# Row maxima turned by DMA, biases added in PSUM, variances by squares, narrow P blocks summed by GpSimd

## The diff under test

- The negated row maxima, in two fp16 halves, were transposed by TensorE and copied out of PSUM by ScalarE; now a transposing DMA turns them from SBUF to SBUF.
- The row biases of the output and the feed-forward projections were a fourth matmul of three bf16 rows; now VectorE adds them (float32) to the PSUM bank.
- The variance of these two products was taken by bn_stats and bn_aggr on VectorE; now ScalarE squares with an accumulator, and VectorE adds the epsilon term.
- The narrow P blocks (344 and 176 columns), which TensorE summed, are now added by GpSimd, two heads in one instruction; of the wide blocks, one per group in kinds 2 and 3 goes from GpSimd to TensorE.
- The factor of exp is read once to a register of ScalarE.
- GpSimd's power for the first layernorm is taken for four row tiles at once.
- The scheduler's lengths are changed, and it may hold a lone pv or sum back (PATIENCE is 0, so it doesn't).

```diff
+    ONPE = (0, 4, 6, 7)          # before: (0, 4, 7, 8)
+    def added(self, u, g):
+        j = u % self.NJ
+        whole = [s for s in range(1, 3 * j + 1) if not self.on_pe(u, g, s)]
+        return whole + [3 * j + 1, 3 * j + 2] * self.narrow_added(u, g)
+    def sum_blocks(self, u, g):
+        j = u % self.NJ
+        whole = [s for s in range(1, 3 * j + 1) if self.on_pe(u, g, s)]
+        if self.narrow_added(u, g):
+            return whole + ["acc"]
...
-                    e.tensor_tensor(P[:, acc, a, :], P[:, acc, a, :], P[:, buf, a, :], ALU.add).then_inc(g_s, 1)
+                    e.tensor_tensor(P[:, acc, h, t0:512], P[:, acc, h, t0:512], P[:, buf, h, t0:512], ALU.add).then_inc(g_s, 1)
...
-                    for r in range(4):
-                        i = e.transpose(half[:, 128 * r:128 * r + 128],
-                                        MHL[:, (4 * u + g) % 2, r, :, :].rearrange("p l a -> p (l a)"), IDH[:, :])
...
-                    e.activation(MROW[:, :], bank("peaks", u, g)[0:8, 0:256].bitcast(F16), ACT.Copy).then_inc(a_m, 1)
...
+                    e.dma_start_transpose(MROW[:, :].rearrange("p (o n) -> p o n", o=1), MHL[:, :]).then_inc(d_h, 16)
...
-                    if kt == 3 and bias is not None:
-                        pe.wait_ge(v_f, FOLDED[1])
-                        i = e.matmul(o, ONB[0:65, :], R3[0:65, bias, :], start=False, stop=True)
...
+                    e.tensor_tensor(bank("proj", job, 0), bank("proj", job, 0), BR[:, k // 2, :], ALU.add).then_inc(v_b, 1)
...
-                    e.bn_stats(STA[:, k, r, :], src).then_inc(v_ln, 1)
-                    e.bn_aggr(MV[:, k, r, :], STA[:, k, r, :]).then_inc(v_ln, 1)
+                    e.activation(yx(u, r) if k == 1 else resid(u, r), bank("proj", job, 0), ACT.Square, scale=512.0 ** -0.5,
+                                 accum_out=SQ[:, k // 2, r:r + 1]).then_inc(a_s, 1)
+                        e.tensor_scalar(RR[:, k, 0, r:r + 1], SQ[:, k // 2, r:r + 1], EC[:, k // 2:k // 2 + 1], None,
+                                        ALU.add, ALU.bypass).then_inc(v_ln, 1)
...
+                    if factor is None:
+                        factor = e.alloc_register("factor")
+                        e.reg_load(factor, EX[0:1, 1:2].bitcast(I32))
...
-                                 scale=EX[:, 1:2]).then_inc(a_e, 1)
+                                 scale=factor).then_inc(a_e, 1)
```

More of the change, by code:

```diff
@@ L21, in most_chunks, with width @@
     return max(len(chunks(384 * j + 96 * (r + 1))) for r in range(4))
[L24 to L31, removed]
+def width(j, sb):
+    return (512, 512, 344, 176)[max(sb - 3 * j + 1, 0)]
 def p_blocks(NB, NJ):
@@ L74, with on_pe, narrow_added, adders @@
     BANKS = 8
+    TOGETHER, PATIENCE = 2, 0
+    EXP = 0.833, 52
     MOST = {"psX": 2, "psW": 2, "psP": 4, "psM": 3, "psS": 4, "psO": 2, "psU": 2, "psH": 2}
-    TURNS = {"open": 1, "SC2": 1, "QKH": 2, "XP0": 1, "XP1": 1, "XTF": 2, "MHL": 2, "MROW": 1,
+    TURNS = {"open": 1, "SC2": 1, "QKH": 2, "XP0": 1, "XP1": 1, "XTF": 2, "MHL": 1, "MROW": 1,
              "XR": 3, "SC": 1}
+    MASKED = (False,) * 4
+    NARROW = (True,) * 4
+    BATCH, QUADS = True, 2
+    ONPE = (0, 4, 6, 7)
+    def on_pe(self, u, g, sb):
+        return sb >= self.ONPE[u % self.NJ]
+    def narrow_added(self, u, g):
+        return self.NARROW[u % self.NJ]
+    def added(self, u, g):
[7 more added lines that the diff above has]
+            return whole + ["acc"]
+        return whole + (["acc"] if self.added(u, g) else [0]) + [3 * j + 1, 3 * j + 2]
+    def adders(self, u, g, sb):
+        j = u % self.NJ
+        if u == self.NU - 1 and g > 1:
+            return [("gp", 0, 2), ("dve", 2, 2)] if g == 2 else [("dve", 0, 2), ("dve", 2, 2)]
+        return [("gp", a, self.QUADS) for a in range(0, 4, self.QUADS)]
+    def adder(self, u, g, sb, a):
+        return [("add", u, g, sb, a0) for who, a0, n in self.adders(u, g, sb) if a0 <= a < a0 + n][0]
+    def added_heads(self, u, g, sb, a):
+        return [n for who, a0, n in self.adders(u, g, sb) if a0 == a][0]
+    def masked_by_dve(self, u, sb):
+        return self.MASKED[u % self.NJ] and sb >= 3 * (u % self.NJ)
+    def adder_on(self, u, g, sb, a):
+        return [who for who, a0, n in self.adders(u, g, sb) if a0 <= a < a0 + n][0]
+    def batches(self, k, u):
+        if not self.BATCH or k or u == 0:
+            return [(r, r + 1) for r in range(4)]
+        return [(0, 4)]
+    def batch(self, k, u, r):
+        return [b for b in self.batches(k, u) if b[0] <= r < b[1]][0]
     def __init__(self, NB, NJ):
@@ L96, in __init__ @@
             self.rank = {key: step[0] for key, step in self.steps.items()}
-            for _ in range(self.ROUNDS):
-                plans.append(self.run())
+            for n in range(self.ROUNDS):
+                self.patience = self.PATIENCE * (n > 0)
+                plan = self.run()
+                if plan is None:
+                    break
+                plans.append(plan)
                 self.rank = self.backwards(window)
@@ L166, in moments @@
     def moments(self, k, u, r, rank, after):
-        self.add("dve", rank, 1060, ("stats", k, u, r), after)
-        self.add("gp", rank, 600, ("rstd", k, u, r), [("dve", "stats", k, u, r), ("dve", "consts")])
         if k % 2:
-            self.add("dve", rank, 680, ("join", k, u, r), [("gp", "rstd", k, u, r),
+            self.add("dve", rank, 620, ("bias", k, u, r), after + [("dve", "fold", 2, k // 2)])
+            self.add("act", rank, 575, ("square", k, u, r), [("dve", "bias", k, u, r)])
+            self.add("dve", rank, 130, ("stats", k, u, r), [("act", "square", k, u, r)])
+        else:
+            self.add("dve", rank, 1060, ("stats", k, u, r), after)
+        r0, r1 = self.batch(k, u, r)
+        if r == r1 - 1:
+            self.add("gp", rank, 600, ("rstd", k, u, r0), [("dve", "stats", k, u, i) for i in range(r0, r1)] + [("dve", "consts")])
+        done = ("gp", "rstd", k, u, r0)
+        if k % 2:
+            self.add("dve", rank, 680, ("join", k, u, r), [done,
                      ("sp", "load_r", u, r) if k == 1 else ("pe", "proj", ("f", u, r), 3)])
             return
-        self.add(self.normer(k, u), rank, 750 if self.normer(k, u) == "dve" else 1000, ("norm", k, u, r), [("gp", "rstd", k, u, r)])
+        self.add(self.normer(k, u), rank, 750 if self.normer(k, u) == "dve" else 1000, ("norm", k, u, r), [done])
     def normer(self, k, u):
@@ L202, in project @@
             before = [("pe", "proj", job, kt - 1)] if kt else needs
-            self.add("pe", rank, 3 * n / 2.4 + (220 if kt == 3 and job[0] in "pf" else 10), ("proj", job, kt),
+            self.add("pe", rank, 3 * n / 2.4 + 10, ("proj", job, kt),
                      before + [("gp", "olow", job[1], kt)] * early,
@@ L278, in attend @@
                     [] if sb else [("psO", ("dve", "out", u, g))])
-            before = []
[L280 to L285, removed]
+                if sb in self.added(u, g):
+                    i = self.added(u, g).index(sb)
+                    for who, a0, n in self.adders(u, g, sb):
+                        before = [("pe", "pv", u, g, 0)]
+                        if i:
+                            was = self.added(u, g)[i - 1]
+                            before = [(self.adder_on(u, g, was, a), *self.adder(u, g, was, a)) for a in range(a0, a0 + n)]
+                        done = [("act", "exp", u, g, sb, a) for a in range(a0, a0 + n)]
+                        add(who, at, 142 + 2.12 * n * w if who == "gp" else 100 + 1.04 * n * w, ("add", u, g, sb, a0), done + before)
@@ new lines, in attend @@
+            before = []
+            for sb in blocks:
+                w = 512 if sb == "acc" else width(j, sb)
+                if sb == "acc":
+                    was = self.added(u, g)[-1]
+                    done = [(self.adder_on(u, g, was, a), *self.adder(u, g, was, a)) for a in range(4)]
+                    at = 3 * j if 3 * j + 1 in blocks else last
+                else:
+                    done = [("act", "exp", u, g, sb, a) for a in range(4)]
+                    at = sb
+                add("pe", s + at / (last + 1) + 0.02, 1.65 * w + 60, ("sum", u, g, sb), done + before,
@@ L286, in attend @@
                     [] if before else [("psU", ("dve", "invert", u, g))])
                 before = [("pe", "sum", u, g, sb)]
[L288 to L293, removed]
@@ L294, in attend @@
-            add("dve", s + 0.95, 1600, ("invert", u, g), [("pe", "sum", u, g, last)]
+            add("dve", s + 0.95, 1600, ("invert", u, g), before
                 + [("dve", "out", *divmod(s - 1, 4))] * (s > 0))
@@ L300, in attend @@
             add("gp", s + 1.1, 1112, ("olow", u, g), [("act", "ohigh", u, g)])
-    def adder(self, u, g, a):
-        return "dve" if u == self.NU - 1 and (g == 3 or g == 2 and a > 1) else "gp"
     def last_use(self, u, g, sb, a):
-        j = u % self.NJ
-        if sb in sum_blocks(j):
```

(123 more changed lines are left out.)

187 lines of the change are left out of this document (89 added, 98 removed).

## The computation

```python
B, T, C, H, D = 4, 2048, 512, 16, 32
def block(x):
    h = layernorm(x)
    q, k, v = heads(h @ Wq + bq), heads(h @ Wk + bk), heads(h @ Wv + bv)
    att = einsum('bhtd,bhsd->bhts', q, k) / sqrt(D)
    # causal, and every fourth key column is left out
    att = where(mask == 0, -inf, att)
    y = einsum('bhts,bhsd->bhtd', softmax(att), v)
    x = x + layernorm(y.reshape(B, T, C) @ Wp + bp)
    # idx: argmax of log_softmax(logits) + gumbel(u)
    return x + layernorm(layernorm(x) @ W[idx] + b[idx])
```

## The kernel as it stood

| | before |
|---|---|
| time, median of 3 | 2316.83 us (2316.63 to 2317.21) |
| span of the profiled execution | 2314.4 us |
| instructions | 42414 |
| share of the span busy: PE, DVE, ACT, POOL | 96%, 74%, 67%, 74% |
| chain by engine | PE 74%, DVE 9%, issue 6%, POOL 5%, ACT 4%, DMA 2% |

### Profiler output for the unedited kernel

One profiled execution on the slowest core, in us unless ns is written; L12 is line 12 of the kernel. 1 busy time (PEld: TensorE's weight loads), 2 busy tenths in 40 slices (PEclk: granted clock), 3 DMA queues, 4 the chain that ended last, 5 costly groups with the idle time before them and its releaser, 6 DMA issues.

```text
span 2314.4 us, 42414 instructions
## 1 busy us (share of the span) xinstructions
PE 2226.8 (96%) x14484; PEld 932.2 (40%) x14484; DVE 1712.2 (74%) x4758; ACT 1558.7 (67%) x2822; POOL 1703.5 (74%) x1563
## 2 busy tenths in 40 slices
PE   4899999999999999999999999999999999999997
PEld 2444433433444443343344444343344444334322
DVE  7978776876477878687368878778728787768876
ACT  7657667677755767667864766767776576675673
POOL 3248699789735879978962769988983486997852
PEclk9999999999999999999999999999999999999998
DMA  7213122112233213112132413111124231211101
GB/s 214 69 35 89 36 56 64 36 29 82 55 93 75 59 41 70 39 35 59 48 92 59 100 31 80 45 34 43 45 60 103 68 78 34 60 46 49 27 1 37
DMA packets 222818, 137.42 MB, mean 59 GB/s; under 512 B 145194, under 2 KB 195082, under 8 KB 222602
## 3 DMA queue, kind: packets, MB, share of 16 engines
q1 hardware_dynamic: 222310, 134.65, 23.5%
q10 hardware_dynamic: 292, 0.07, 0.0%
HBM read 39.69 MB, written 16.78 MB: 24 GB/s over the span
## 4 chain that ended last, share of the span: by engine, by line
PE 74%; DVE 9%; issue 6%; POOL 5%; ACT 4%; DMA 2%; SPq 0%; POOLq 0%; ACTq 0%; DVEq 0%
PE acc L1310 13%; PE acc L1346 13%; PE acc L1330 12%; PE acc L1281 9%; PE acc L1282 9%; PE acc L1283 9%; PE acc L1361 5%; POOL P L845 3%; ACT P L960 3%; DVE MP L1065 2%; PE acc L1334 2%; DVE acc L1061 2%; DVE STA L1016 1%; PE acc L1286 1%; PE acc L1318 1%
## 5 line engine op out<-in xcount | busy, mean ns | idle before, releaser
L960 ACT ACTIVATE P<-acc,EX 128x512 f32<-128x512 f32 (+2 forms) x1920 | 1084.5, 637 | 421.8 <-PE acc L1330 204.0
L845 POOL TENSOR_TENSOR P<-P 128x512 f32<-128x512 f32 x982 | 1219.4, 1277 | 65.1 <-PE acc L1346 51.3
L1065 DVE TENSOR_REDUCE MP<-acc 128x1 f32<-128x512 f32 (+1 forms) x1088 | 718.4, 679 | 172.2 <-PE acc L1310 169.4
L1310 PE MATMUL acc<-KST,QST 96*128 96x512 f16 (+10 forms) x2112 | 596.0, 334 | 24.7 <-DVE MP L1065 8.1
L1330 PE MATMUL acc<-QST,KST 98*128 98x512 f16 (+2 forms) x1920 | 589.2, 355 | 13.5 <-ACT P L960 6.6
L1061 DVE CUSTOM_DVE_ANT_0 acc<-acc,CB 128x96 f32<-128x96 f32 (+7 forms) x1024 | 450.3, 455 | 189.0 <-PE acc L1310 186.6
L1346 PE MATMUL acc<-P,V 128*32 128x512 f32 (+2 forms) x3840 | 430.6, 545 | 1.4 <-ACT P L960 0.9
L1310 PEld LDWEIGHTS acc<-KST,QST 96*128 96x128 f16 x2112 | 192.8, 97 | 364.7 <-issue 62.6
L1330 PEld LDWEIGHTS acc<-QST,KST 98*128 98x128 f16 x1920 | 183.2, 97 | 280.5 <-ACT P L960 69.5
L824 POOL TENSOR_TENSOR RR<-RR,NHALF 128x1 f32<-128x1 f32 x256 | 140.9, 555 | 185.8 <-DVE RR L1022 105.0
L836 POOL TENSOR_TENSOR QKL<-SC,QKH 128x384 f16<-128x384 f32 (+1 forms) x128 | 134.3, 1049 | 123.5 <-ACT QKH L935 123.4
(11 more groups left out here) (152 smaller groups left out, 2506.2 us busy)
## 6 DMA issues: line engine op xcount, KB each, us to landing
QST<-QKH SPq DMA_DIRECT2D x128, 128.0 KB, 3.2
XR<-in_L_attn_x_dram SPq DMA_DIRECT2D x60, 256.0 KB, 2.9
out_dram<-XR SPq DMA_DIRECT2D x60, 256.0 KB, 2.2
KST<-QKH SPq DMA_DIRECT2D x128, 96.0 KB, 2.6
XB<-in_L_attn_x_dram SPq DMA_DIRECT2D x48, 252.0 KB
QST<-QKL SPq DMA_DIRECT2D x64, 128.0 KB, 3.3
KST<-QKL SPq DMA_DIRECT2D x64, 96.0 KB, 2.7
XB<-in_L_attn_x_dram SPq DMA_DIRECT2D x20, 256.0 KB, 3.2
```

Of the source, the lines that this page charges most:

```text
L845: e.tensor_tensor(P[:, acc, a, :], P[:, acc, a, :], P[:, buf, a, :], ALU.add).then_inc(g_s, 1)
L960: e.activation(P[:, p_buf[u, g, sb_], a, t0:512], bank(*step)[:, t0:512], ACT.Exp, scale=EX[:, 1:2]).then_inc(a_e, 1)
L1065: e.tensor_reduce(maxima(u, g)[:, r, a, ci:ci + 1], bank(*s)[:, 0:n], AX.X, ALU.max).then_inc(v_m, 1)
L1310: i = e.matmul(bank(*s)[:, 0:n], QST[0:96, h, 128 * r:128 * r + 128], KST[0:96, h, c0:c0 + n], start=True, stop=True)
```

## Timing with the edit

Change in run time: -2.7%.

The kernel after takes 2253.8 us (median of 4 runs, 2248.25 to 2260.6) against 2317.02 us before (median of 4, 2316.63 to 2317.4), a ratio of 0.9731 with a 95% interval of 0.9711 to 0.975: 63 us faster. The profiled execution has a span of 2250.2 us, where before had 2314.4.

The account below looks back on a forecast made before the run. TensorE was taken to bound the kernel, busy 2226.8 us of the span. Savings on bias matmuls, transposes, sums and tile changes summed to 70 to 88 us, giving about 2238 us, range 2212 to 2276 us.

Parts of the forecast that it names:

- less work on TensorE: Whole kernel: what the change takes from TensorE comes off the time if other engines keep feeding it; 70 to 88 us.
- The sums: Sums on TensorE: 128 wide steps at 135 us replace 224 steps at 166.7 us, 32 us less.
- The bias matmuls: Output and feed-forward projections: dropping 128 bias matmuls, 49.2 us busy and 1% of the chain, saves about 23 us.
- The transposes: Row maxima: dropping 256 TensorE transposes of 220 ns, 1% of the chain, saves 15 to 23 us.
- fewer changes between tile shapes: TensorE: fewer changes between small sum tiles and full matmuls may give up to 10 us more.
- that the exps are off the path: ScalarE's 1408 wide exps of 694 ns can only shorten with a factor not read as a tensor; no gain counted.
- that the new arrangement costs nothing but 1 to 3 us at the end: DMA turning and bias, square, statistics path: longer latency but ordered far enough ahead, except 1 to 3 us at the end.
- The danger that was named: GpSimd's pair additions hold P buffers, last sums wait: 1.5 us stall in each of 64 groups, about 2335 us; slower 0.05.

## Afterwards

### Why the prediction was nearly right, and where it was not

The forecast was 2238 us, 2212 to 2276, faster with a chance of 0.93. The time was 2253.8 us, 63 us less than before where 79 were forecast. It lies so near partly by luck: two terms that the sum lacks, a gain from the shorter exps and a loss to waiting, have opposite signs. Without the first, that is with the factor of exp read as a tensor again, the kernel took 2276.92 us in the better of two orders, at the upper edge of the range.

**The main cause is less work on TensorE, and this held.** The forecast read from TensorE's 96% and its share of the chain that whatever is taken from it comes off the time. With all that work put back (sums as before, a zero matmul in place of the bias matmul, four small matmuls in place of the transposes) and GpSimd's additions as before too, everything else left as in the kernel after, the kernel took 2321.87 us, 68.1 us more than the kernel after, and slightly more than before. None of the gain is left without it.

**The sums, forecast at 32 us, measured 31.9.** With the sums alone put back the kernel took 2285.74 us against 2253.8. The agreement is closer than the spread of the runs, which leaves such a difference open by about 5 us. The reading by steps (96 wide steps in 101.3 us, so 128 in 135) met the profile after, 135.4 us.

**The bias matmuls, forecast at about 23 us, measured 18.1.** A matmul of zeros put back in each of the 128 projections gave 2271.91 us. The 23 us came from a share of the chain rounded to 1%, so 18.1 is within its rounding and the spread of the runs. The 128 matmuls' own busy time, 49.2 us, is far above both: with the zeros put back TensorE's busy time rose by only 25.2 us, and its idle time fell by 6.2.

**The transposes, forecast at 15 to 23 us, come out at 18.1** as what is left of the 68.1 us; they weren't put back alone. No run shows the up to 10 us for fewer changes between tile shapes: such a gain would be part of what the sums cost when put back, and their 31.9 us leave almost nothing over the 31.3 by which their busy time differs (166.7 against 135.4).

**Wrong step: that the exps are off the path.** The forecast said of the factor of exp in a register instead of a tensor only that the exps can only get shorter, and gave it no term and no part in the sum. An exp of 512 columns went from 694 to 604 ns. With the factor read as a tensor again, in the same order, the kernel took 2289.83 us, 36.0 us more than the kernel after; with the order of all engines made anew for the longer exps 2276.92 us, still 23.1 us more. Of the 79.2 us by which TensorE's busy time fell, some 20 are the exps' doing: the same matmuls in the same order were busy 2167.7 us with the longer exps and 2147.6 with the shorter. In the kernel before, the register alone brought 7.4 us (2308.55 us). So the two halves of the change need one another: without the register, the other parts together would have brought 39 us (2315.97 - 2276.92) in the order made for the longer exps, not 63. A likely reason is that TensorE, with less work of its own, runs through its list sooner and meets the exp whose score bank, or whose P, it needs next; this is argued, not shown, since ScalarE's new squares and GpSimd's pair additions were in these runs too. The sign of it in the trace is TensorE's weight loads waiting for an exp: in the three products of attention 142.3 us in the kernel after, 225.9 with the tensor factor, 170.9 with that and an order made for it. It is a sign and no price: in the kernel before they waited 141.8 us, as long as in the kernel after, and the register cut this by 40.3 us for a gain of 7.4. ScalarE was busy only 64% to 70% of the span, and TensorE 95% in all three: neither share shows it. The Trainium skill, page "ScalarE: Activation LUTs", section "What ACT_TABLE_LOAD costs", says that each operand read by pointer, one value a partition, adds about 93 ns to an activation; the 90 ns here agree.

**Wrong step: that the new arrangement costs nothing but 1 to 3 us at the end.** With all of TensorE's work back, the kernel has shorter exps than before, worth 7.4 us in the kernel before, and yet is 5.6 us slower. If the exps are worth as much here, some 13 us were given away elsewhere (an estimate), and TensorE's idle time says as much: 101.1 us against 87.6 before. Part of the 13 us may be the clock's: TensorE's mean granted clock was 0.989 (median of these runs) against 0.992 in before, 7 us by an estimate (0.003 of 2321 us). In the kernel after the idle time is 102.6 us, 15.0 more than before. The last 150 us have 3.0 of these, so the end was forecast rightly; the first 100 us have another 3.0, and 9.1 lie between, which the forecast had put at nothing because the longer paths were ordered far enough ahead. With all of TensorE's work back the middle is still idle for 39.8 us, where before had 29.0. What the trace names in the kernel after: in the first group a wait of 5.7 us for the DMAs of the maxima, where the transposes had waited 2.4; 11.1 us for turned rows at the end, where before had 8.4; 2.4 us more at the scales at the start. In the middle the waits are small and scattered, and most are for exps and maxima, as before; those for GpSimd's sums (2.1 us, before 0.5), for the maxima's DMAs (1.9) and for turned rows (1.6, before none) grew. Which part of the change each belongs to stays open, since the order of all engines changed with it: with the factor as a tensor and the order made for it, no matmul waits for the maxima's DMAs at all.

**The danger that was named did not come.** GpSimd's larger additions were to hold the P buffers and stall each of 64 groups for 1.5 us, 96 us in all. Exps waiting for GpSimd rose only from 48.0 to 72.1 us, and not for the pair additions: with one head in each addition again and the narrow blocks back on TensorE they waited 71.1 us, with the factor as a tensor again 39.1. The shorter exps raised it: in the kernel before, the register alone took it from 48.0 to 64.3 us. The sums waited 4.5 us for GpSimd in all.

### What to carry to other kernels

When one engine is busy 95% of the span, the work taken from it does come off the time, but ask also which instruction it alternates with: a 90 ns shorter exp in the loop score, exp, product was worth 7 us in the kernel in which TensorE had more to do and 23 to 36 us in the one in which it had less. Shares of busy time don't show this. The waits of the weight loads do, between two runs of one kernel; the chain is less sure: with the longer exps ScalarE had 14% of it in one order and 4% in the other, and the kernel lost 36 and 23 us. Where a scheduler orders the steps, change its lengths with the instruction: a third of the loss from the longer exps went away with an order made for them (one such order was tried).

### What was not expected of the hardware

- **TensorE's busy time is not its work.** The same 13332 matmuls in the same order were busy 2147.6 us with the short exps and 2167.7 us with the long ones; in the kernel before, 2226.8 and 2217.1 us with the register. The Trainium skill, page "Perfetto Trace Analysis", section "Identifying the Most-Contended Engine", warns that the busy share of matmuls is no good measure of how near the engine is to its limit; these pairs agree with it.
- **GpSimd's addition of two heads at once saves little but something:** 2369 ns for 1024 columns against 2 x 1277 = 2554, so 185 ns per pair, and (2369 - 1277) / 512 = 2.13 ns for each further column.
- **The runs of the kernel after spread more,** 12.35 us in 4 runs, against 0.8 us for the before beside it and 4.75 us in 13 other runs of before. TensorE's mean granted clock goes with it: 0.991 in the run of 2248.25 us, 0.988 in that of 2260.6 us, which would be worth about 7 us of the 12 (an estimate, 0.003 of 2254 us). The clock fell at the start and at the end of the profiled executions; in the middle it averaged 1.00. Two windows of the kernel after (width, then busy us and count of PE, PEld, DVE, ACT and POOL, the clock, DMA share, GB/s):

```profile
80.00:100.00 20.00, 16.90 (x99) 8.01 (x97) 15.13 (x62) 8.83 (x18) 6.12 (x5) 0.73 0.29 66
...
2220.00:2240.00 20.00, 8.95 (x36) 3.46 (x34) 14.87 (x37) 6.56 (x16) 9.96 (x13) 0.74 0.22 43
```

Between 80 and 100 us the granted clock averaged 0.73, part at 2.4 GHz and part at 1.2. These are two low stretches. The first (0.50, which is 1.2 GHz, from 75 to 82.5 us) began during the wait of 5.7 us for the maxima's DMA. The second (0.50 from 92.5 to 97.5 us) came after 7.5 us in which TensorE was busy for 4.4, with a wait of 2.3 us for GpSimd's sum. The kernel before averaged 0.89 between 80 and 100 us. It has the first stretch too (0.50 from 75 to 82.5 us), without that DMA, after 5 us in which TensorE was busy for 1.6; it lacks the second. So the maxima's DMA is not needed for the first fall. Whether the wait for the sum brings the second wasn't tried.
